# Distance attention with 32-deep scores and grouped exponentials, and a new instruction order in six layers

**Profiler page.** How to read it: one execution, slowest core, us unless ns; L and a number is a source line. 1 busy time by engine, 2 the same in 40 slices (tenths; PEclk the granted TensorE clock), 3 DMA queues, 4 the chain that set the end, 5 groups by cost and what they waited for, 6 DMA issues and landing times.

```text
span 2159.3 us, 78174 instructions
## 1 busy us (share of the span) xinstructions
PE 1911.7 (89%) x33500; PEld 1545.6 (72%) x33500; DVE 1516.5 (70%) x2525; ACT 1485.2 (69%) x2288; POOL 1274.9 (59%) x681
## 2 busy tenths in 40 slices
PE   6899998658988988998999998998898898999996
PEld 6455555537877877877877877787787787787775
DVE  2878776357867776777877776786677777677762
ACT  2488878536766776777776776776677677777763
POOL 1000000057777876878777786777777687767661
PEclk7999999879999999999999999999999999999996
DMA  4000000012232322223232332223232223323130
GB/s 138 9 1 1 0 1 0 6 37 68 52 76 58 85 71 69 66 68 85 60 80 51 78 77 69 68 55 83 61 92 56 67 68 76 76 58 76 39 81 16
DMA packets 69502, 123.05 MB, mean 57 GB/s; under 512 B 15088, under 2 KB 17008, under 8 KB 68656
## 3 DMA queue, kind: packets, MB, share of 16 engines
q1 hardware_dynamic: 69168, 118.19, 22.8%
HBM read 21.15 MB, written 2.62 MB: 11 GB/s over the span
## 4 chain that ended last, share of the span: by engine, by line
PE 64%; DVE 15%; issue 12%; ACT 5%; POOL 4%; DMA 1%; DVEq 0%; SPq 0%; POOLq 0%; ACTq 0%
PE ps L682 9%; PE ps L642 9%; PE ps L656 6%; PE ps L732 6%; PE ps L630 5%; PE ps L695 4%; PE ps L634 4%; PE ps L631 4%; PE ps L666 3%; DVE arena L1031 3%; PE ps L510 3%; DVE arena L1018 2%; DVE arena L986 2%; POOL arena L1486 2%; PE ps L532 1%
## 5 line engine op out<-in xcount | busy, mean ns | idle before, releaser
L1467 POOL TENSOR_TENSOR arena<-arena 128x1024 f32<-128x1024 f32 x192 | 453.4, 2370 | 52.0 <-DVE arena L986 52.0
L974 DVE TENSOR_TENSOR arena<-ps,tab 128x1024 f32<-128x1024 f32 x192 | 234.2, 1220 | 224.5 <-ACT arena L1279 212.2
L1474 POOL TENSOR_TENSOR arena<-arena 128x1024 f32<-128x1024 f32 x192 | 361.8, 1904 | 30.3 <-DVE arena L1011 30.3
L1279 ACT ACTIVATE arena<-ps 128x1024 f32<-128x1024 f32 x192 | 196.1, 1021 | 231.8 <-PE ps L634 231.7
L1480 POOL TENSOR_TENSOR arena<-arena 128x1024 f32<-128x1024 f32 x96 | 184.4, 1921 | 238.2 <-DVE arena L1025 238.2
L630 PE MATMUL ps<-w_hi,x_hi 128*128 128x512 f32 x576 | 261.2, 453 | 52.1 <-DVE arena L986 34.2
L1486 POOL TENSOR_TENSOR arena<-arena 128x1024 f32<-128x1024 f32 x96 | 182.8, 1904 | 113.6 <-DVE arena L1039 113.6
L682 PEld LDWEIGHTS ps<-arena 64*64 64x64 f32 x12288 | 196.1, 137 | 63.2 <-issue 63.2
L631 PE MATMUL ps<-w_lo,x_hi 128*128 128x512 f32 x576 | 232.8, 404 | 6.5 <-issue 6.5
L682 PE MATMUL ps<-arena 64*64 64x32 f32 x12288 | 210.1, 222 | 29.4 <-issue 28.0
L986 DVE TENSOR_TENSOR arena<-ps,tab 128x1024 f32<-128x1024 f32 x192 | 230.6, 1201 | 0.0
(11 more groups left out here) (130 smaller groups left out, 3845.2 us busy)
## 6 DMA issues: line engine op xcount, KB each, us to landing
arena<-arena SPq DMA_DIRECT2D x672, 128.0 KB
arena<-arena SPq DMA_DIRECT2D x96, 64.0 KB
arena<-w_qk SPq DMA_DIRECT2D x10, 512.0 KB, 4.0
arena<-w_att SPq DMA_DIRECT2D x6, 512.0 KB, 4.2
wo<-w_att SPq DMA_DIRECT2D x24, 128.0 KB, 3.0
w<-w_ffn SPq DMA_DIRECT2D x6, 341.0 KB, 3.4
tables<-arena SPq DMA_DIRECT2D x1, 1536.0 KB, 5.1
tab<-tables SPq DMA_DIRECT2D x6, 256.0 KB, 3.2
```

Source lines behind the costliest of these rows:

```text
L974: nc.vector.tensor_tensor(rotated[f].rearrange("p (h d) -> p h d", d=DH), p_ps.rearrange("p (h d) -> p h d", d=DH), rep(tab[u.layer % 2][: ...
L1467: nc.gpsimd.tensor_tensor(rotated[f], rotated[f], sines[int(f[1])], ALU.add).then_inc(S["add_" + f], 1)
L1474: nc.gpsimd.tensor_tensor(r, r, rep(ninv[f], 2, DH), ALU.mult).then_inc(S["scl_" + f], 1)
```

**Old kernel.**

| what | value |
|---|---|
| time, median of 3 runs | 2155.09 us (2152.03 to 2160.3) |
| profiled execution: own time, span | 2161.41 us, 2159.3 us |
| busy: TensorE, its weight load, VectorE, ScalarE, GpSimd | 89%, 72%, 70%, 69%, 59% |
| chain that ended last | PE 64%, DVE 15%, issue 12%, ACT 5%, POOL 4% |
| distance attention in the timeline | about 100 to 420 us |
| six layers | about 460 to 2150 us |

**Reference program.**

```python
# 8 batches of 256 tokens, 128 channels, 16 heads
h = layernorm(x) * (1 + ca) + sa
q, k, v = heads of 8 channels of h @ w.T + b
d2 = maximum(q2[..., :, None] + k2[..., None, :] - 2.0 * qk, 1e-12)
attn = softmax(-sqrt(d2), axis=-1)
x = x + ga * ((attn @ v) @ wo.T + bo)            # the distance attention
h = layernorm(x) * (1 + cb) + sb
for i in range(6):                               # the six layers
    h = local_attention_layer(shift_tokens(h)) + h   # 16 heads of 64, windows of 32, rotary, l2 norms
    h = ffn_layer(shift_tokens(h)) + h               # layernorm, a * gelu(gate), hidden 341
x = x + gb * h
```

**Patch.** The distance attention is rewritten (projection with two products that hold the squares, scores 32 deep for each head into four banks, subtraction of the row minimum on GpSimd, one exponential for each group of four heads, row sums from a column of ones in the values, reciprocals after a turn to token order, output projected from 128 channels at once). Its loops are unrolled. Of the distance attention only new lines are shown here; the functions that they replace stand above. The weights are prepared by more small loads and VectorE operations at the start. In the six layers no operation changes; the order of the parts in the steps of TensorE, VectorE, ScalarE and GpSimd and the order in which banks are handed on do.

```diff
-        TB = [("evP0", 2), ("evP1", 2), ("ev_q0", 1), ("ev_q1", 1), ("ev_k0", 1), ("ev_k1", 1)]
-        SB = [("msk1", 2), ("evO0", 2), ("evO1", 2), ("msk0", 1)]
-        F6 = [("add2", 4), ("gat1", 3), ("res", 2)]
-        F7 = [("cen", 3), ("fsd", 3), ("norm", 3), ("gat0", 3), ("gat2", 3)]
+        TB = [("ev_k1", 2), ("evP0", 2), ("evP1", 2), ("ev_q0", 1), ("ev_q1", 1), ("ev_k0", 1)]
+        SB = [("msk0", 2), ("msk1", 2), ("evO0", 2), ("evO1", 2)]
+        F6 = [("res", 3), ("add2", 4), ("gat1", 3)]
+        F7 = [("gat0", 4), ("gat2", 4), ("cen", 3), ("fsd", 3), ("norm", 3)]
...
+            def d_project(U, c):
+                left(f"qk{c}", U)
                 for j in range(2):
+                    i = pe.matmul(PS[0][:, TOKENS * j:TOKENS * j + TOKENS], w1a[:, j, 128 * c:128 * c + 128],
+                                  batch(h1, U), start=True, stop=True)
+                i.then_inc(S["d_qk"], 1)
+            def d_scores(U, c):
+                n = 4 * U + c
+                pe.wait_ge(S["d_aug"], 2 * n + 2)
+                if n:
+                    pe.wait_ge(S["d_cl"], 8 * n)
+                for t in range(TILES):
+                    for u in range(4):
+                        p = slice(32 * u, 32 * u + 32)
+                        i = pe.matmul(PS[4 + u][:, TOKENS * t:TOKENS * t + TOKENS],
+                                      aug[c % 2][p, 0, 128 * t:128 * t + 128], aug[c % 2][p, 1, :],
+                                      start=True, stop=True, skip_group_check=True)
+                    i.then_inc(S["d_sc"], 1)
...
+            def d_attend(U, c):
+                for u in range(4):
+                    moved(pe, U, 4 * c + u)
+                pe.wait_ge(S["d_vs"], U + 1)
+                if 4 * U + c:
+                    pe.wait_ge(S["d_oc"], 4 * U + c)
                 for jt in range(TILES):
                     for u in range(4):
+                        h = 4 * c + u
+                        i = pe.matmul(PS[1][32 * u:32 * u + 32, 0:TOKENS], v1[U % 2][:, jt, h, :], pt1[:, h % 8, jt, :],
+                                      start=(jt == 0), stop=(jt == 1), skip_group_check=True)
+                i.then_inc(S["d_pv"], 1)
+            def d_tokens(U, t):
+                pe.wait_ge(S["d_oc"], 4 * U + 4)
+                left(f"w{t}", U)
+                for c in range(4):
+                    i = pe.transpose(PS[0][:, 128 * c:128 * c + 128], osb1[:, c, 128 * t:128 * t + 128], ident)
+                i.then_inc(S["d_w"], 1)
...
+                run(d_turn, 2, 15)
+                run(d_attend, 2, 2)
+                run(d_turn, 1, 0)
+                run(d_turn, 1, 1)
+                run(d_attend, 2, 3)
+                run(d_values, 1)
+                run(d_turn, 1, 2)
+                run(d_tokens, 2, 0)
+                run(d_scores, 1, 3)
+                run(d_tokens, 2, 1)
+                run(d_turn, 1, 3)
+                run(d_project, 0, 0)
+                run(d_turn, 1, 4)
+                run(d_turn, 1, 5)
+                run(d_turn, 1, 6)
+                run(d_scores, 0, 0)
+                run(d_project, 0, 1)
+                run(d_attend, 1, 0)
+                run(d_turn, 1, 7)
+                run(d_turn, 1, 8)
+                run(d_turn, 1, 9)
+                run(d_project, 0, 2)
+                run(d_turn, 1, 10)
+                run(d_attend, 1, 1)
+                run(d_scores, 0, 1)
+                run(d_turn, 1, 11)
+                run(d_turn_o, 2)
+                run(d_turn, 1, 12)
+                run(d_out, 2)
+                run(d_turn, 1, 13)
+                run(d_scores, 0, 2)
+                run(d_turn, 1, 14)
+                run(d_project, 0, 3)
...
+                run(scores, 2, 0)
+                run(hidden, 4, 0)
+                run(turn, 2, "k1")
+                run(project, 1, "k1")
+                run(hidden, 4, 2)
                 run(scores, 2, 1)
-                run(project, 1, "k1")
-                run(out_proj, 3, 0, False)
+                run(out_proj, 3, 0, True)
+                run(out_proj, 3, 1, False)
+                run(project, 1, "v0")
                 run(down, 4)
+                run(project, 1, "v1")
                 run(mean, 3)
-                run(project, 1, "v0")
                 run(turn_p, 2, 0)
+                run(project, 0, "q0")
+                run(turn_p, 2, 1)
+                run(attend, 2, 0)
+                run(turn, 1, "q0")
                 run(variance, 3)
-                run(project, 1, "v1")
+                run(project, 0, "q1")
                 run(spread, 3)
-                run(turn_p, 2, 1)
-                run(project, 0, "q0")
-                run(turn, 1, "q0")
-                run(hidden, 3, 0)
-                run(attend, 2, 0)
                 run(turn, 1, "q1")
-                run(project, 0, "q1")
                 run(attend, 2, 1)
                 run(turn, 1, "k0")
-                run(hidden, 3, 2)
+                run(project, 0, "k0")
                 run(hidden, 3, 1)
-                run(scores, 1, 0)
-                run(project, 0, "k0")
-                run(turn, 1, "k1")
-                run(out_proj, 2, 1, True)
...
+            def d_aug(U, c, j):
+                n = 4 * U + c
+                dve.wait_ge(S["d_mul"], 2 * n + 2)
+                if n >= 2:
+                    dve.wait_ge(S["d_sc"], 2 * n - 2)
+                if n == 0 and j == 0:
+                    dve.wait_ge(S["prep"], PREP)
+                nc.vector.scalar_tensor_tensor(out=aug[c % 2][:, j, :], in0=PS[0][:, TOKENS * j:TOKENS * j + TOKENS],
+                                               scalar=add_col[:, j, c:c + 1], in1=mul1[c % 2][:, j, :],
+                                               op0=ALU.add, op1=ALU.mult).then_inc(S["d_aug"], 1)
...
+                for t in range(TILES):
+                    dve.wait_ge(S["d_sc"], 2 * n + 2)
+                    for u in range(4):
+                        h = 4 * c + u
                         k = 2 * h + t
+                        nc.vector.tensor_scalar(dist[U % 2][:, h, t, :], PS[4 + u][:, TOKENS * t:TOKENS * t + TOKENS],
                                                 1e-12, None, ALU.max, ALU.min,
+                                                accum_out=dmin[U % 2][:, k:k + 1]).then_inc(S["d_cl"], 1)
...
+            def d_inv(U, t):
+                dve.wait_ge(S["d_w"], 2 * U + t + 1)
+                if U:
+                    dve.wait_ge(S["d_on"], 2 * U + t - 1)
+                o = PS[0].rearrange("p (h r) -> p h r", h=HEADS)
+                nc.vector.reciprocal(inv1[:, t, :], o[:, :, 8]).then_inc(S["d_ri"], 1)
+            def d_norm(U, t):
+                dve.wait_ge(S["d_ri"], 2 * U + t + 1)
+                if U:
+                    dve.wait_ge(S["d_tO"], U)
+                o = PS[0].rearrange("p (h r) -> p h r", h=HEADS)
+                nc.vector.tensor_tensor(on1[:, t, :].rearrange("p (h d) -> p h d", h=HEADS), o[:, :, 0:8],
+                                        rep(inv1[:, t, :], 2, 8), ALU.mult).then_inc(S["d_on"], 1)
...
+                run(cosine, 1, "k0")
                 run(sine, 1, "k0")
+                run(mask_add, 2, 0)
+                run(gate, 4, 0)
+                run(row_max, 2, 0)
+                run(gate, 4, 1)
+                run(cosine, 1, "k1")
                 run(mask_add, 2, 1)
+                run(sine, 1, "k1")
                 run(row_max, 2, 1)
+                run(gate, 4, 2)
+                run(residual, 3)
                 run(row_sum, 2, 0)
-                run(residual, 3)
-                run(cosine, 1, "k1")
                 run(row_inv, 2, 0)
-                run(sine, 1, "k1")
-                run(norm_max, 1, "q")
+                run(add_down, 4)
+                run(row_sum, 2, 1)
+                run(row_inv, 2, 1)
                 run(centre, 3)
-                run(row_sum, 2, 1)
-                run(add_down, 4)
-                run(row_inv, 2, 1)
                 run(norm_inv, 1, "q")
-                run(rstd, 3)
                 run(norm2, 1, "k0")
-                run(normal, 3)
                 run(norm2, 1, "k1")
                 run(norm_max, 1, "k")
                 run(cosine, 0, "q0")
                 run(sine, 0, "q0")
                 run(norm_inv, 1, "k")
                 run(norm2, 0, "q0")
-                run(gate, 3, 0)
+                run(rstd, 3)
+                run(normal, 3)
                 run(cosine, 0, "q1")
                 run(sine, 0, "q1")
                 run(norm2, 0, "q1")
-                run(gate, 3, 1)
-                run(mask_add, 1, 0)
-                run(gate, 3, 2)
-                run(row_max, 1, 0)
-                run(cosine, 0, "k0")
+                run(norm_max, 0, "q")
...
+            def d_factor(U, c):
+                n = 4 * U + c
+                act.wait_ge(S["d_qk"], n + 1)
+                if n >= 2:
+                    act.wait_ge(S["d_aug"], 2 * n - 2)
+                for j in range(2):
```

(245 more changed lines are left out.)

415 lines of the change are left out of this document (74 added, 341 removed).

**Effect.** New time over old: 0.9937, so faster.

The kernel after took 2140.84 us (median of 5 runs, 2138.37 to 2143.04) against 2155.09 us before, a ratio of 0.9937 (95% interval 0.9907 to 0.9966). The profiled execution took 2138.37 us, with a span of 2136.3 us. So 14 us were gained, where 61 were forecast.

A forecast was written before the change was run, and what follows sets the result against it. No engine was to fill the attention step, gaps setting 34 us a batch; TensorE was 92% busy in the layers. 2155 - 48 (attention) - 5 (tail, unrolling) + 4 (preparation) - 12 (layers) = 2094 us, range 2035 to 2150.

The forecast's parts named there:

- an argument about named waits: Six layers: residual wait 5.9 us in 300, about 10 in 300 with others, 55 us at most; 12 us counted.
- its strongest rival: Layers: new order adds 2 us to each of 48 units, some 96 us, ending at 2202 us; slower given 0.08.
- 34 us a batch: Distance attention: a batch falls from about 40 us to 34 us, saving 48 us over eight batches.
- The sum for ScalarE, 28 us: Distance attention: four grouped exponentials of 1.9 us, square roots, moves, factors and two more table loads sum to 28 us.
- no engine then fills the step: Distance attention: TensorE about 26 us, VectorE and ScalarE 28 us each, all below the expected 34 us a batch.
- 6 us of gaps for fixed order and latency: Distance attention: fixed order, single score banks and the exponential's chain leave gaps between 28 us of engine work and 34 us.
- where 26 and 28 were forecast: Distance attention: busy time a batch of about 26 us on TensorE and 28 us on VectorE.
- The chain root, subtract, exponential and the single set of score banks: Distance attention: this chain and score, clamp, score on one set of banks were to leave gaps, giving 34 us a batch.
- where 5 to 6 were forecast: Distance attention: 32-deep scores of four heads overlap in four banks, costing 5 to 6 us a batch, from 15.
- would eat part of the gain: TensorE's clock: it could fall because TensorE is emptier and take part of the gain; no size or separate chance given.

**Why the prediction was wrong.**

The main cause of the measured outcome: the new order of the layers moved the turn (the transpose on TensorE) of the rotated queries behind an attention product, while VectorE needs the buffer that this turn empties for the next unit. VectorE stands at least 2.4 us in each unit between 500 and 1100 us, and TensorE stands 2.2 us behind it. This took back nearly all that the new attention gained. With a second buffer at that one place, and nothing else changed, the kernel took 1989.1 us in place of 2140.8. With the old order in the layers it took 2036.3 us, and the second buffer added to that old order gained nothing (2040.8 us), so of these two orders only the one with the late turn is held by the buffer. With the old order and only this turn moved back it took 2138.4 us; there TensorE also waited 58.2 us for a PSUM bank, so that run does not separate the buffer from the bank.

The layers were forecast to gain 12 us from an argument about named waits: TensorE waited 5.9 us in 300 for the residual, so some of that could go. That wait did go. The step that failed is that, since the work is unchanged, the new order gives 12 us: a list of the waits of before cannot show the wait that the new order makes. It could have been read from the code. The rotation of the queries waits for the turn of the unit before, there is one buffer, and the diff puts the attention product of 2.1 us ahead of that turn. The forecast named a slower order of the layers as its strongest rival, at 2 us a unit; the runs put the loss at 104.6 us, 2.2 us a unit, so this part of the rival came true. The kernel still ended faster because the attention gained twice what was forecast. That 2140.8 us lies inside the stated range of 2035 to 2150 us is luck: the stretch ahead of the layers came out 54 us better than forecast and the layers, by the traces, some 92 us worse, and the two errors partly cancel.

The attention was forecast at 34 us a batch, 49 us less in all; the traces show 102.8 us less ahead of the layers. The sum for ScalarE, 28 us, was right: two loads of the exponential's table one step apart start at 180.08 and 208.62 us, 28.5 us.

```profile
180.08 1.28 ACT L1211 ACT_TABLE_LOAD   x1
208.62 1.28 ACT L1211 ACT_TABLE_LOAD   x1
```

The failed step is "no engine then fills the step", with 6 us of gaps for fixed order and latency. ScalarE filled it, busy 48.91 of 50 us; so a batch took 5.5 us less than forecast, in eight batches 44 of the 54 us that this stretch gained beyond the forecast. TensorE and VectorE stayed under their sums, at some 23.6 and 24.2 us a step (41.49 and 42.41 of 50 us) where 26 and 28 were forecast. The chain root, subtract, exponential and the single set of score banks cost nothing that shows: in 200 us of the new kernel ScalarE waited 1.1 us for the subtraction ahead of the exponential. The scores cost 4.6 us in 32-deep form, where 5 to 6 were forecast.

That the grouped exponential carries part of this was tested, in a single run: with one exponential for each head and token tile the attention took 38.8 us longer. What the other parts of the rewritten attention gave was not tried one by one. The grouping carries less than the durations say. Eight exponentials of 499 ns took 3.29 us, one of 2,048 elements 1.92. The Trainium skill, "ScalarE: Activation LUTs", in the section "What ACT_TABLE_LOAD costs", gives a fixed part to each activation and says that activations back to back overlap by about 93 ns; the starts here, some 400 ns apart, agree with it.

The clock was named as something that "would eat part of the gain". It did, but in the layers: the granted clock fell to 1.2 GHz for some microseconds at some of the waits for the sine product (0.50 from 832 to 834 us), and TensorE was busy 52.5 us longer for the same matmuls than with the second buffer, with a mean clock of 0.924 in place of 0.956. It is a result of the wait here and went with it. It does not follow every such loss: the old order with only the turn moved back lost 102 us at the same mean clock, 0.959; its waits for the sine product were shorter, 44.2 us in 93 where the new order has 120.2 us in 53.

**What to carry to other kernels.**

When the order of a software pipeline is changed, list for each tile with a single buffer who frees it and who waits for it, and see what is now put between the two: here an order with an operation of 2.1 us ahead of the one that frees a buffer cost 2.2 us a unit. Try the buffer before the order: the new order was worth 47 us over the old one (1989 against 2036 us) once the buffer was doubled, and cost 105 without it. What in the new order gives the 47 us was not tried. The Trainium skill, "Perfetto Trace Analysis", in the section "Optimization Strategy", says that the same gap repeating on the engine that should be full can mean that there is not enough memory for the next tile; the gap of about 2.2 us in each unit, closed by one more buffer of 1,024 columns, agrees.

Judge a change with two parts by the stretch of each part. A time that moved by 0.6% held a gain of 103 us and a loss of 80.

**What the runs showed that was not expected.**

A step of the new attention took 28.5 us, within 0.6 us of ScalarE's busy time in it (at 48.91 of 50 us, 27.9), although every batch crosses four engines in turn.

TensorE's waits for the sine product fell by 99.3 us with the second buffer for the rotated queries (120.2 to 20.9), and the kernel gained 151.8. TensorE's busy time for the same matmuls fell by 52.5 us, with the mean granted clock going from 0.924 to 0.956.
